# Product attention on four heads at a time, with one maximum entry per unit

**Trace summary.** One profiled execution on the slowest core, in us unless ns is written; L12 is line 12 of the kernel. 1 busy time (PEld: TensorE's weight loads), 2 busy tenths in 40 slices (PEclk: granted clock), 3 DMA queues, 4 the chain that ended last, 5 costly groups with the idle time before them and its releaser, 6 DMA issues. The chain is left out here.

```text
span 2863.8 us, 41039 instructions
## 1 busy us (share of the span) xinstructions
PE 2655.2 (93%) x12304; PEld 1646.7 (57%) x12304; DVE 1605.8 (56%) x3751; ACT 1091.6 (38%) x2488; POOL 624.5 (22%) x537
## 2 busy tenths in 40 slices
PE   6999998699799998799999999999999999796999
PEld 5777776487577776444444444444444443375787
DVE  4555555567343321767766676767766664133764
ACT  3444544111022121055555555555555456311111
POOL 1334332223034231111111111111111111001321
PEclk9999999899899999599999999999999999898999
DMA  4111210332345554713233333322333320382342
GB/s 116 45 45 44 76 41 30 104 132 88 130 156 165 167 176 147 126 37 59 62 61 61 62 67 67 61 51 47 63 60 62 56 56 8 97 221 98 107 132 74
DMA packets 374713, 247.45 MB, mean 86 GB/s; under 512 B 276016, under 2 KB 282800, under 8 KB 374576
## 3 DMA queue, kind: packets, MB, share of 16 engines
q1 hardware_dynamic: 372400, 237.66, 31.9%
q0 software_dynamic: 2176, 8.39, 0.9%
HBM read 153.47 MB, written 92.27 MB: 86 GB/s over the span
## 5 line engine op out<-in xcount | busy, mean ns | idle before, releaser
L1779 ACT ACTIVATE exps_b<-banks_b 128x512 f32<-128x512 f32 (+3 forms) x1280 | 611.7, 531 | 578.7 <-PE banks_b L1697 564.2
L1797 DVE TENSOR_REDUCE piece_peaks_b<-banks_b 128x1 f32<-128x512 f32 (+3 forms) x1152 | 659.8, 598 | 299.6 <-PE banks_b L1663 292.7
L1715 PE MATMUL banks_b<-exps_b,values_b 128*33 128x512 f32 (+3 forms) x2560 | 598.4, 549 | 0.0
L1663 PE MATMUL banks_b<-keys_b,queries_b 96*128 96x512 f32 (+3 forms) x1280 | 522.5, 436 | 19.7 <-DMA keys_b<-kT 17.8
L1663 PEld LDWEIGHTS banks_b<-keys_b,queries_b 96*128 96x128 f32 x1280 | 241.3, 197 | 424.8 <-DVE piece_peaks_b L1797 223.2
L1631 POOL TENSOR_TENSOR exps_b<-exps_b,since_b 128x256 f32<-128x256 f32 x256 | 186.1, 727 | 1045.6 <-ACT exps_b L1779 1045.3
L1697 PE MATMUL banks_b<-queries_b,keys_b 97*128 97x512 f32 (+3 forms) x1280 | 385.4, 381 | 21.7 <-ACT exps_b L1779 13.5
L1697 PEld LDWEIGHTS banks_b<-queries_b,keys_b 97*128 97x128 f32 x1280 | 236.4, 194 | 90.1 <-ACT exps_b L1779 37.6
L1715 PEld LDWEIGHTS banks_b<-exps_b,values_b 128*33 128x33 f32 x2560 | 96.0, 110 | 188.4 <-issue 164.7
L1003 ACT ACTIVATE xT_high_e<-banks_e 128x512 fp32r<-128x512 f32 x64 | 34.4, 602 | 282.6 <-PE banks_e L197 282.6
L396 POOL TENSOR_TENSOR probs_a<-probs_a,over_sums_a 128x512 f32<-128x512 f32 x64 | 65.9, 1040 | 294.9 <-DVE over_sums_a L722 294.9
(11 more groups left out here) (251 smaller groups left out, 4342.3 us busy)
## 6 DMA issues: line engine op xcount, KB each, us to landing
queries_b<-qT SPq DMA_DIRECT2D x192, 128.0 KB, 3.0
keys_b<-kT SPq DMA_DIRECT2D x192, 128.0 KB, 3.1
x_e<-x SPq DMA_DIRECT2D x16, 1024.0 KB, 6.0
result_e<-x SPq DMA_DIRECT2D x16, 1024.0 KB, 5.5
x_a<-x SPq DMA_DIRECT2D x8, 1024.0 KB, 7.5
result_a<-x SPq DMA_DIRECT2D x8, 1024.0 KB, 5.4
x<-result_a SPq DMA_DIRECT2D x8, 1024.0 KB, 4.3
x<-result_e SPq DMA_DIRECT2D x8, 1024.0 KB, 7.4
```

The costliest lines, as they stand in the source:

```text
L1663: pe.matmul(banks[:, piece_bank(n), 0:width], queries[e][0:ROWS, h, tile(i)], keys[e][0:ROWS, h, CHUNK * k : CHUNK * k + width], start=Tru ...
L1715: last = pe.matmul(banks[64 * h : 64 * h + WITH_SUM, PRODUCTS + c % 2, CHUNK - width :], values[e][:, j, h, :], exps[u % KEPT][:, h, 0:wid ...
L1779: act.activation(exps[u % KEPT][:, h, 0:width], banks[:, score_bank(u, h), 0:width], ACT.Exp, scale=B_SCALE).then_inc(exp_done[h], 1)
L1797: last = dve.tensor_reduce(piece_peaks[:, h, i, k : k + 1], banks[:, piece_bank(n), 0:before], AX.X, ALU.max)
```

**Old kernel.**

| what | us |
|---|---|
| median of three runs | 2868.46 |
| profiled execution, its own time | 2865.49 |
| its span in the profile | 2863.8 |
| TensorE matmul busy | 2655.2 (93%) |
| VectorE busy | 1605.8 (56%) |
| ScalarE busy | 1091.6 (38%) |
| GpSimd busy | 624.5 (22%) |

**Task.**

```python
HEADS = 16                                   # head width 512 / 16 = 32
q, k, v = (x @ Wq), (x @ Wk), (x @ Wv)       # reshaped to (B, T, H, 32)
scores = jnp.einsum('bthd,bshd->bhts', q, k)
scores = scores * jnp.tril(jnp.ones((T, T))) # later tokens score 0, they are not left out
attn = jax.nn.softmax(scores / T ** 0.5, axis=-1)
out = jnp.einsum('bhts,bshd->bthd', attn, v).reshape(B, T, H * 32) @ Wo
```

**Change tried.** Attention now works on four heads (a quad), eight times, in 40 units each. The pieces become 36 entries per quad, one per unit in the 36 units that do not end a chunk. An entry multiplies four heads' high parts alone (32 rows each, at row offsets 0, 32, 64, 96) into banks 0 to 3, and VectorE reduces all four banks in one instruction. Scores and the turned outputs and peaks take turns in banks 4 and 5. Products of four heads go to four 32-partition ranges of bank 6. The denominators come from a matmul with ones into bank 7; of 15 units per quad, GpSimd first adds the exponentials together (12 additions), and three matmuls take these in. Products follow two units after the scores. Queries and keys are held once instead of twice, with separate high parts for the entries. Intermediate tensors are stored by token, and the experts' weights are loaded in each of the two expert stages.

```diff
-        pieces = [(h, i, k) for h in range(2) for i in range(TQ) for k in range(i // TT + 1)]
-        LAG = 3
+        for c in range(QC):
+            entries += [("whole", TT * c + t, k) for t in range(TT) for k in range(c)]
+            entries += [("diagonal", c, c), ("third", c, c), ("second_and_fourth", c, c)]
+        LAG = 2
+        SHARED = {0: (), 1: (0, 1, 3), 2: (0, 1, 3, 5, 7), 3: (0, 1, 3, 5, 7, 9, 11)}
-        queries = [sbuf(f"queries{e}", [P, 2, T], f32r) for e in range(2)]
-        keys = [sbuf(f"keys{e}", [P, 2, T], f32r) for e in range(2)]
+        queries = sbuf("queries", [P, QC, QUAD, CHUNK], f32r)
+        keys = sbuf("keys", [P, QC, QUAD, CHUNK], f32r)
+        queries_high = sbuf("queries_high", [P, T], f32r)
+        keys_high = [sbuf(f"keys_high{e}", [P, T], f32r) for e in range(2)]
-        PIECE_BANKS, SCORE_BANKS, PRODUCTS = (0, 1, 2), (3, 4, 5), 6
+        PAIR_BANKS, OUT_BANK, SUM_BANK = (4, 5), 6, 7
...
+            def add_share(g, u, phase):
...
+                pool.tensor_tensor(shared[:], other[:], exps[u % KEPT][:], ALU.add).then_inc(share_added, 1)
...
+            def entry(e, g, ahead, n):
...
+                wait_for(pe, entry_taken, ENTRIES * q + n)
...
+                for at, i, j, tiles in blocks:
+                    for h in range(QUAD):
+                        rows = slice(B_DIM * h, B_DIM * (h + 1))
+                        last = pe.matmul(
+                            banks[:, h, P * at : P * (at + tiles)], queries_high[rows, tile(i)],
+                            keys_high[eq][rows, P * j : P * (j + tiles)], start=True, stop=True,
+                        )
...
+            def take_bank(g, phase, use):
...
+                wait_for(pe, bank_drained, n - 1)
...
+            def products(e, g, u, phase, back):
...
+                for h in range(QUAD):
+                    rows = slice(B_DIM * h, B_DIM * (h + 1))
                     last = pe.matmul(
-                        banks[64 * h : 64 * h + WITH_SUM, PRODUCTS + c % 2, CHUNK - width :], values[e][:, j, h, :],
-                        exps[u % KEPT][:, h, 0:width], start=j == 0, stop=j == TT * c + TT - 1,
+                        banks[rows, OUT_BANK, CHUNK - width :], values[e][:, j, rows], exps[u % KEPT][:, h, 0:width],
+                        start=j == 0, stop=j == TT * c + TT - 1,
                     )
...
+            def add_columns(g, c, what, width, first, last):
...
+                for h in range(QUAD):
+                    done = pe.matmul(
+                        banks[B_DIM * h : B_DIM * (h + 1), SUM_BANK, CHUNK - width :], ones[:], what[:, h, 0:width],
+                        start=first, stop=last,
+                    )
...
+            def at(e, g, u, phase):
...
+                    scores(g, u, phase, (0, 1))
+                if due:
+                    entry(e, g, ahead, n)
+                elif up is not None:
+                    products(ep, gp, up, phase, back)
+                if scored(phase):
+                    scores(g, u, phase, (2, 3))
+                if due and up is not None:
+                    products(ep, gp, up, phase, back)
+                if up is not None:
+                    sums(gp, up)
+                for c in turns_at(u, phase):
+                    turn_peaks(g, phase, c)
+                for c in ends_at(u, phase, LAG + 1):
+                    turn_sums(g, phase, int(u < LAG + 1), c)
...
+                if kind == "whole":
+                    dve.tensor_reduce(piece_peaks[:, :, a, 3 + k], four, AX.X, ALU.max).then_inc(entry_taken, 1)
```

More of the change, by code:

```diff
@@ L862, in _ @@
             norm.load(sp, x_in, 0)
[L863 to L867, removed]
+            for dst, src in experts.constants:
+                sp.dma_start(dst, src).then_inc(experts.constants_loaded, 16)
+            for n in range(3):
+                experts.weights.load(sp, n)
             for i in range(1, 3):
@@ L971, in _ @@
                 tile_product(H_BANKS[t], xT, experts.down, t)
-            if load_experts:
-                experts.weights.wait(pe, 2)
+            experts.weights.wait(pe, 2)
             def step(i, last):
@@ L1015, in _ @@
                 high(k, X_BANKS[k], xT.high[:, k, :])
-            if load_experts:
-                for n in range(3):
-                    experts.weights.write_high(act, n)
+            for n in range(3):
+                experts.weights.write_high(act, n)
             copy_logits(0)
@@ L1092, in _ @@
                 low(k, X_BANKS[k], xT, k)
-            if load_experts:
-                for n in range(3):
-                    experts.weights.write_low(dve, n)
+            for n in range(3):
+                experts.weights.write_low(dve, n)
             start_gate(0)
@@ L1122, in _ @@
             all_steps(dve, step, peeled=2)
-HEAD_PAIRS = B_HEADS // 2
-PAIR_DIM = 2 * B_DIM
-WITH_SUM = B_DIM + 1
+    return experts
+QUAD = 4
+QUAD_DIM = QUAD * B_DIM
+QUADS = BATCH * B_HEADS // QUAD
 def project_qkv(nc, x_in, qT, kT, v, later, w):
@@ L1193, in _ @@
                     row, token = b * -D + (BATCH - 1) * D, c * -CHUNK + (CHUNKS_PER_SEQUENCE - 1) * CHUNK
-                    pair = b * -HEAD_PAIRS + (BATCH - 1) * HEAD_PAIRS
+                    first = b * -T + (BATCH - 1) * T + token
                     def store_split(dst, src, done):
@@ L1212, in _ @@
                     sp.wait_ge(bank_drained, start + V0 + TT)
-                    for t in from_last:
-                        store_by_pair(v, values, t, values_stored)
+                    store_by_token(v, values, values_stored)
                     sp.wait_ge(bank_drained, start + K0 + KT)
@@ L1414, in causal_product_attention @@
+        entries = []
+        for c in range(QC):
+            entries += [("whole", TT * c + t, k) for t in range(TT) for k in range(c)]
+            entries += [("diagonal", c, c), ("third", c, c), ("second_and_fourth", c, c)]
+        ENTRIES = len(entries)
+        last_entry = [entries.index(("second_and_fourth", c, c)) for c in range(QC)]
+        LAG = 2
         KEPT = 5
-        RING = 3
-        DIAGONALS = TQ
-        ends = [sum(TT * d + TT for d in range(c + 1)) - 1 for c in range(QC)]
+        AHEAD = ENTRIES // 2
@@ L1418, in causal_product_attention @@
+        TAIL = LAG + 3
         NORM_STEPS = 2
[L1420 to L1427, removed]
-        queries = [sbuf(f"queries{e}", [P, 2, T], f32r) for e in range(2)]
-        keys = [sbuf(f"keys{e}", [P, 2, T], f32r) for e in range(2)]
-        values = [sbuf(f"values{e}", [P, TQ, 2, WITH_SUM]) for e in range(2)]
@@ L1433, in causal_product_attention @@
[L1433 to L1443, removed]
@@ L1473, in causal_product_attention @@
[L1473 to L1498, removed]
-            for u in range(TAIL):
-                at(1, GPAIRS - 1, UNITS + u)
@@ L1502, in is_last, with width_of @@
-        def is_last(g):
-            return isinstance(g, int) and g == GPAIRS - 1
-        def loads(e, g):
-            return 8 * PARTS * (g + 2 - e)
+        SHARED = {0: (), 1: (0, 1, 3), 2: (0, 1, 3, 5, 7), 3: (0, 1, 3, 5, 7, 9, 11)}
+        SHARED_UNITS = [units.index((c, j)) for c in range(QC) for j in SHARED[c]]
         def query_start(c, j):
             return max(CHUNK * c, P * j)
+        def width_of(u):
+            c, j = units[u]
+            return CHUNK * (c + 1) - query_start(c, j)
@@ L1512, in is_diagonal, with entry_at @@
+        slots = [u for u in range(UNITS) if u not in end_unit]
+        def entry_at(u):
+            if u not in slots:
+                return None
+            n = slots.index(u) + AHEAD
+            return divmod(n, ENTRIES)
+        TURN_LAG = 2
+        TURN_AT = {}
+        for c in range(QC):
+            at = [u for u in slots if entry_at(u)[1] == last_entry[c]][0]
+            ahead, at = entry_at(at)[0], at + TURN_LAG
+            TURN_AT[c] = (ahead - at // UNITS, at % UNITS)
         def is_diagonal(u):
@@ L1518, in diagonals, with opens_sharing, shares, flushes @@
             return sum(is_diagonal(n) for n in range(u + 1))
+        def opens_sharing(u):
+            c, j = units[u]
+            return j == SHARED[c][0]
+        def shares(u):
+            return sum(n <= u and not opens_sharing(n) for n in SHARED_UNITS)
+        def flushes(u):
+            c, j = units[u]
+            return bool(SHARED[c]) and j == TT * c + 1
+        def column_sums(u):
+            return sum((n not in SHARED_UNITS) + flushes(n) for n in range(u + 1))
+        queries = sbuf("queries", [P, QC, QUAD, CHUNK], f32r)
@@ new lines, in causal_product_attention @@
+        keys = sbuf("keys", [P, QC, QUAD, CHUNK], f32r)
+        queries_high = sbuf("queries_high", [P, T], f32r)
+        keys_high = [sbuf(f"keys_high{e}", [P, T], f32r) for e in range(2)]
+        values = [sbuf(f"values{e}", [P, TQ, QUAD_DIM]) for e in range(2)]
+        later_values = [sbuf(f"later_values{e}", [P, TT, QUAD_DIM]) for e in range(2)]
```

(274 more changed lines are left out.)

511 lines of the change are left out of this document (216 added, 295 removed).

**After the run.** Slower: a run takes 2.7% more time than it did.

The changed kernel took 2948.08 us, the median of four runs (2936.70 to 2959.81), against 2869.62 us before, the median of its four runs: a ratio of 1.0269, 95% interval 1.0242 to 1.0296. It is slower by 2.7%. The profiled execution took 2936.70 us, with a span of 2935.0 us.

A forecast was written before the change was run, and what follows sets the result against it. TensorE was taken to set the attention stage's pace: score parts 73, products 37, sums 23 and turns about 10 gave 143 us per quad against 154, some 90 us gained over eight quads; forecast 2770 us, range 2650 to 2865.

The forecast's parts named there:

- off the path: Attention stage, GpSimd: twelve additions of about 4 us each, with masks some 75 us per quad, claimed not to set the time.
- Four 32-wide products: Attention products on TensorE: four heads' 32-wide products expected to take about 1.05 us, as two heads' did before.
- The way to the slower side: Attention products and sums overlap only in pairs: 2.1 us a set, kernel about 3230 us; slower overall had chance 0.15.
- A full unit with column sums: Attention unit on TensorE: score part 1.97 us, products 1.05 us and column sums 1.05 us.
- the score part: Scores of four heads passing two banks in a full attention unit: estimated 1.97 us, the entry fitting into its wait.
- reloading the banks: Score banks in attention: about 0.45 us more, beside 0.43 us from score to exponential and 1.08 us for two exponentials.
- products and sums: TensorE's products and column sums in a full attention unit: 1.05 us for each set.
- 143 against 154: Attention time per four heads: 143 us forecast against 154 us before, a gain of 11 us on each of eight quads.
- the bound of 2.75: VectorE's reduction of four banks in attention: at most 2.75 us, from 687 ns per 512 columns; about 100 us per quad.
- the first peak pass: Peak pass, first one: now half a quad, expected to be some 10 us shorter.
- loading the experts' weights again: Experts' weights loaded again: expected to cost about as much as the some 10 us saved on the first peak pass.

**Why the prediction was wrong.**

The forecast was 2770 us, faster by 98 us, 90 of them in the attention stage; the kernel took 2948 us, slower by 78. The main cause is that GpSimd's long additions hold small VectorE instructions until they end, and TensorE waits behind these: with the four instructions that normalise a chunk moved ahead on VectorE, and nothing else changed, the kernel took 2786 us.

The step that failed is the one that set GpSimd's twelve additions per four heads aside: about 4 us each, with the masks some 75 us of GpSimd's time, "off the path". The size was nearly right (4.55 us each; all GpSimd work in the score stage is 653 / 8 = 82 us per four heads), and GpSimd never became the slowest engine. But VectorE cannot run every instruction beside such an addition. The add of 16 denominator columns, whose two inputs are both in SBUF, is mostly issued just after an addition begins, and then ends with it: 4134 ns at the median, 174 at the shortest. The row-maximum reduction of the next entry stands behind it on VectorE, the next entry on TensorE waits for that reduction, and TensorE takes its work in order. These waits add up to 116 us between 1250 and 2420 us, of which 89 follow the held add and 15 a multiplication by -1 that is held in the same way. After them the granted clock is lower: 0.89 over the score stage, 0.98 before the change.

That this is the main cause is shown, not argued. With the additions cut to 16 of 512 columns per head, and all waits and order kept, the kernel took 2779 us. With the additions whole and VectorE's four normalising instructions merely placed before the entry's reduction, it took 2786 us, 162 us less than the changed kernel. There the score stage is 155 us shorter: 88 us of idle time, and 67 us of busy time for the same matmuls at a higher granted clock (0.95). With no additions at all, and 96 more sets of column sums on TensorE, it took 2855 us, still 93 us less.

The Trainium skill states it, page "SBUF — State Buffer", section "Who interferes with whom": a VectorE instruction with two SBUF inputs contends with a GpSimd instruction that reads SBUF, and whichever was issued second waits for the whole of the other. The trace agrees: VectorE was issued second by 0.46 us and ended 0.03 us after the addition.

What held:
- Four 32-wide products run together in the time of two 33-wide ones: eight matmul records, for four heads, take 1.06 us; two heads took 1.05 us before. The way to the slower side that the prediction named, products overlapping only in pairs, did not happen.
- A full unit with column sums was reckoned at 1.97 + 1.05 + 1.05 = 4.07 us; one in which TensorE does not wait for an entry takes 3.97 us (1785.79 to 1789.76 in the profile of the changed kernel). Here two errors of opposite sign cancel in part: the score part, of which 0.45 us for reloading the banks was taken from no row, takes 2.11 us (to 1787.90) and not 1.97, and products and sums together take 1.86 us and not 2.10.
- Four heads were to take 143 us. Once normalising is moved they take 1182 / 8 = 148 us, against 1262 / 8 = 158 before: a gain of 10 us where 11 were forecast. The forecast had 143 against 154, so both of its sides were 4 to 5 us low, and the difference came out well partly by luck. In the changed kernel they take 1337 / 8 = 167 us.
- VectorE's reduction of four banks takes 2.29 us, below the bound of 2.75.

What missed without weight: the first peak pass was to be 10 us shorter, but the scores begin 1.2 us later; loading the experts' weights again was to cost as much, but the second expert stage is only 1.0 us longer. A lower granted clock was not in the sum at all: with 0.98 in this stage before the change, idle time looked like a cost of its own length only.

**What to carry to other kernels.**

An engine with time to spare is not free: before giving GpSimd a long instruction, list the VectorE instructions that may be issued while it runs and read SBUF (here an add with two SBUF inputs and a multiplication with one were held, and reductions were not), and see who waits behind them. When a tiny instruction has a mean of microseconds, look at what else ends at the same moment. Often the order of issue can be changed instead of the work: here one block moved up on VectorE turned a loss of 2.7% into a gain of 2.8%, and left the multiplication held. Whether moving that too would gain more was not run.

**What the runs showed of the hardware that was not expected.**

Which VectorE instructions are held depends on the kind. The reduction of 2048 columns from SBUF with one input took 2287 to 2290 ns in all 32 instances, among them eight that began while an addition ran, such as one at 1797.74 us with an addition running from 1797.27. The multiplication of 16 columns by -1, also with one SBUF input, took 175 ns at the median, but the eight instances that began while an addition ran took 3.45 to 3.62 us, and each ended within 0.05 us of the addition's end. All 24 denominator adds that began during an addition ended with it in the same way. The instances in the changed kernel (shortest/median/longest ns):

```profile
L2034 DVE TENSOR_REDUCE piece_peaks_b<-scratch_b x32: 2287/2288/2290, 1154.0 to 2470.1; 128x16 f32<-128x2048 f32 x32
...
L2051 DVE TENSOR_SCALAR minus_peaks_b<-peaks_b x32: 174/175/3617, 1161.1 to 2478.9; 128x16 fp32r<-128x16 f32 x32
...
L2062 DVE TENSOR_TENSOR denominator_b<-turned_sums_b,later_count_b x32: 174/4134/4146, 1243.6 to 2544.6; 128x16 f32<-128x16 f32 x32
```

One held multiplication in the timeline of the changed kernel, and one reduction that was not held:

```profile
1805.41 4.57 POOL L1796 TENSOR_TENSOR shared_b<-shared_b,exps_b 128x2048 f32<-128x2048 f32 x1 [3.58 <-ACT exps_b L1989]
...
1806.40 3.62 DVE L2051 TENSOR_SCALAR minus_peaks_b<-peaks_b 128x16 fp32r<-128x16 f32 x1
```

```profile
1797.27 4.56 POOL L1796 TENSOR_TENSOR shared_b<-shared_b,exps_b 128x2048 f32<-128x2048 f32 x1 [5.38 <-ACT exps_b L1989]
1797.74 2.29 DVE L2034 TENSOR_REDUCE piece_peaks_b<-scratch_b 128x16 f32<-128x2048 f32 x1
```

The same section of the Trainium skill's page "SBUF — State Buffer" has both: reductions never contend with GpSimd on this chip, while `tensor_scalar`, the kind of this multiplication, can, in its two-port modes; the first row agrees, and the held instances of the second agree, though the trace does not show the mode.
